# Twenty-two idle matrix products ahead of the first transposes, and one memset that waits for the normalised pieces

**Profiler page.** How to read it: one execution, slowest core, us unless ns; L and a number is a source line. 1 busy time by engine, 2 the same in 40 slices (tenths; PEclk the granted TensorE clock), 3 DMA queues, 4 the chain that set the end, 5 groups by cost and what they waited for, 6 DMA issues and landing times.

```text
span 574.4 us, 12829 instructions
## 1 busy us (share of the span) xinstructions
PE 523.2 (91%) x4012; PEld 245.4 (43%) x4066; DVE 472.4 (82%) x862; ACT 453.2 (79%) x950; POOL 335.4 (58%) x688
## 2 busy tenths in 40 slices
PE   2557899998999999999999999999999999999894
PEld 1242435443354435453455435543454434443332
DVE  5789898988987998979987998889887899789524
ACT  1342698888988898889888898889887888788882
POOL 4353387266853586467756686468657555564651
PEclk9866799998999999999999999999999999999998
DMA  5493134030520343030610243031601202010000
GB/s 183 124 278 93 43 129 122 3 85 2 178 73 2 85 142 109 3 100 11 209 36 21 83 166 86 1 102 44 195 15 44 62 13 75 1 63 1 3 19 38
DMA packets 41300, 43.70 MB, mean 76 GB/s; under 512 B 2064, under 2 KB 39440, under 8 KB 41232
## 3 DMA queue, kind: packets, MB, share of 16 engines
q1 hardware_dynamic: 40944, 42.34, 24.7%
q10 hardware_dynamic: 288, 0.53, 0.3%
HBM read 21.50 MB, written 20.97 MB: 74 GB/s over the span
## 4 chain that ended last, share of the span: by engine, by line
PE 74%; ACT 10%; issue 7%; DVE 6%; POOL 1%; DMA 1%; POOLq 0%; ACTq 0%; DVEq 0%
PE pv_ps L835 21%; PE s_ps L802 19%; PE st_ps L816 19%; PE mix_ps L730 5%; ACT probs L679 5%; PE mix_ps L781 3%; DVE tops L1026 2%; PE mix_ps L744 2%; ACT diag L650 2%; ACT top_t L664 1%; PE mix_ps L775 1%; POOL probs L1183 1%; PE st_ps L744 1%; ACT sums_t L686 1%; PE mix_ps L764 1%
## 5 line engine op out<-in xcount | busy, mean ns | idle before, releaser
L679 ACT ACTIVATE probs<-st_ps 128x512 f32<-128x512 f32 (+2 forms) x624 | 318.5, 571 | 63.0 <-PE st_ps L816 54.7
L1026 DVE TENSOR_REDUCE tops<-s_ps 128x1 f32<-128x512 f32 (+4 forms) x496 | 293.5, 631 | 46.7 <-PE s_ps L802 41.3
L802 PE MATMUL s_ps<-k_op,q_op 96*128 96x128 bf16 (+3 forms) x1152 | 232.5, 280 | 17.6 <-DMA k_op<-split_dram 5.3
L816 PE MATMUL st_ps<-q_op,k_op 128*128 128x512 bf16 (+3 forms) x714 | 206.7, 326 | 3.6 <-ACT probs L679 3.0
L1183 POOL TENSOR_SCALAR_AFFINE_SELECT probs<-probs 128x128 f32<-128x128 f32 (+2 forms) x368 | 128.9, 368 | 88.9 <-ACT probs L679 87.3
L835 PE MATMUL pv_ps<-probs,v_op 128*32 128x512 f32 (+3 forms) x1536 | 160.6, 498 | 0.8 <-POOL probs L1183 0.6
L816 PEld LDWEIGHTS st_ps<-q_op,k_op 128*128 128x128 bf16 x768 | 69.3, 98 | 150.7 <-ACT probs L679 110.7
L802 PEld LDWEIGHTS s_ps<-k_op,q_op 96*128 96x128 bf16 x1152 | 98.4, 99 | 69.0 <-DVE tops L1026 21.1
L650 ACT ACTIVATE diag<-s_ps 128x512 f32<-128x512 f32 x128 | 77.5, 606 | 11.2 <-PE s_ps L802 11.2
L1035 DVE TENSOR_REDUCE tops<-diag 128x8 f32<-128x1024 f32 x64 | 77.5, 1210 | 0.7 <-POOL diag L1141 0.5
L1141 POOL TENSOR_SCALAR_AFFINE_SELECT diag<-diag 128x1024 f32<-128x1024 f32 x64 | 69.9, 1093 | 13.0 <-ACT diag L650 12.5
(11 more groups left out here) (111 smaller groups left out, 420.7 us busy)
## 6 DMA issues: line engine op xcount, KB each, us to landing
split_dram<-qk_p SPq DMA_DIRECT2D x36, 384.0 KB, 3.4
q_op<-split_dram SPq DMA_DIRECT2D x32, 288.0 KB
k_op<-split_dram SPq DMA_DIRECT2D x32, 288.0 KB
out<-y SPq DMA_DIRECT2D x8, 256.0 KB, 2.0
split_dram<-qk_p SPq DMA_DIRECT2D x6, 288.0 KB, 4.4
split_dram<-probs SPq DMA_DIRECT2D x6, 288.0 KB, 3.9
x_all<-x SPq DMA_DIRECT2D x3, 512.0 KB, 6.7
split_dram<-qk_p SPq DMA_DIRECT2D x6, 96.0 KB, 2.1
```

What stands on the lines that cost most here:

```text
L679: act.activation(probs[:, buffer(n, t, RING, NAU), 0:w], st_ps[:, buffer(n, t, STBANKS, NAU), 0:w], ACT.Exp, scale=SCALE)\
L802: mm = pe.matmul(s_ps[:, buffer(n, t, SBANKS, NSU), c * w:(c + 1) * w], q_op[0:MROW, t % OPS, h, P * i:P * (i + 1)], k_op[0:MROW, t % OPS, ...
L816: mm = pe.matmul(st_ps[:, buffer(n, t, STBANKS, NAU), c * nq:(c + 1) * nq], k_op[:, t % OPS, h, P * kb:P * (kb + 1)], q_op[:, t % OPS, h, ...
L1026: dve.tensor_reduce(tops[:, half, i % 4, heads[0]:heads[-1] + 1, slot], s_ps[:, buffer(n, t, SBANKS, NSU), 0:len(heads) * nk * P].rearrang ...
```

**Starting point.**

| what | value |
|---|---|
| time, median of three | 574.38 us |
| profiled execution: its own time, its span | 576.25 us, 574.4 us |
| busy: PE, DVE, ACT, POOL | 523.2 (91%), 472.4, 453.2, 335.4 us |
| granted TensorE clock, mean; 10 to 20 us; 34 to 36 us; 40 to 42 us | 0.967; 1.00; 0.50; 1.00 |
| PE busy in 0 to 5 us, in 5 to 10 us | 0.00, 0.37 us |
| identity ready: start and length of the cast to `identb` (POOL) | 1.59, 0.29 us |
| first copy of a transposed piece, `xn_t` (ACT) | 11.43 us, 0.58 long |
| low part of piece 1 (DVE, two products) | 22.59 us, 1.47 long |
| load of the first `q_op`, `k_op` issued; first scores | 21.92 and 22.31; 26.78 us |

**Computes.**

```python
xn = (x - mean(x)) / sqrt(var(x) + 1e-5)
q, k, v = split(xn.reshape(b, c, 16, 8) @ Wqkv + bqkv)           # per head
att = softmax((q @ k.T / sqrt(8)) * tril(ones(c, c), k=-1))       # masked scores are 0, not -inf
s = (att @ v) @ Wr + br
g = silu(fp8(clip(xn / input_scale)) * input_scale @ (weight_fp8 * weight_scale).T + bias)
out = x + s * g
```

**Modification.** PE runs 22 products of the bf16 identity with itself, repeated over 512 columns, into the first bank of the scores, as soon as the identity is there, and waits until the last is done. Nothing reads their result. The third memset of the first set of operands, which came right behind the second, now waits until eight blocks (two pieces) of `xn` are written.

```diff
+WARM = 22
...
         @block.tensor
         def _(pe):
             pe.wait_ge(S["pool_const"], 3)
+            wide = identb[:, :].rearrange("p (n k) -> p n k", n=1).to_broadcast([P, PB, P])
+            for n in range(WARM):
+                mm = pe.matmul(s_ps[:, 0, :].rearrange("p (n k) -> p n k", n=PB), identb[:, :], wide, start=True, stop=True)
+            mm.then_inc(S["warm_done"], 1)
+            pe.wait_ge(S["warm_done"], 1)
...
                 pool.memset(k_op[64:128, mine, :, :].bitcast(F32), 0.0).then_inc(S["zeros_set"], 1)
                 pool.wait_ge(S["zeros_set"], first + 1)
+                if first == 0:
+                    pool.wait_ge(S["xn_ready"], 2 * PB)
                 pool.memset(k_op[MROW:MROW + NP3, mine, :, :].bitcast(F32), TWO_ONES).then_inc(S["rows_set"], 1)
                 pool.wait_ge(S["rows_set"], 2 * first + 2)
```

More of the change, by code:

```diff
@@ L394, in small_bank @@
             return pv_ps[:, :] if kind == "xt" and p == 1 else mix_ps[:, :]
-        for name in """waited x_loaded0 x_loaded1 x_loaded2 x_loaded3 x_loaded4 early_loaded late_loaded
+        for name in """waited warm_done x_loaded0 x_loaded1 x_loaded2 x_loaded3 x_loaded4 early_loaded late_loaded
                 stats_done mean_done norm_ready sqrt_done setup_dve
```

**Effect.** Run time went down by 0.68%.

The changed kernel took 570.96 us, the median of five runs (570.48 to 571.41), against 574.63 us for the kernel before in the same comparison (573.87 to 576.8): 3.67 us less, a ratio of 0.9932 with a 95% interval of 0.9917 to 0.9947. The forecast was 569.8 us and a range of 567.6 to 572.4.

The account below looks back on a forecast made before the run. The prediction took the first 24 us as a serial chain that nothing overlaps. Memset 1.5 us plus clock 3.0 us gave 4.5 us, from 574.4 to 569.8 us, range 567.6 to 572.4 us.

Parts of the forecast that it names:

- The memset, 1.5 us: In the serial start, moving POOL's third memset behind both normalised pieces frees 1.49 us of DVE's statistics chain.
- That the start was at the low level: PE's transposes at the start, 0.27 us each, were read as 1.2 GHz despite the profile's granted 1.00.
- When the idle products end: PE's idle products start at about 1.9 us and, if the clock rises halfway, end near 9 us, in time.
- That the first copy waits for the second square root: At the start, the first copy off PE waits for that square root anyway, until near 9.9 us.
- The clock's term, 3.0 us: q and k passes at 2.4 GHz save 1.9 us in each of pieces 0 and 1; 3.0 counted, some hidden.
- That the start moves all the rest: Nothing overlaps the first 24 us, so what is saved there should move the whole rest forward, 4.5 us in sum.
- The strongest way to the other side: Rival at the start: idle products stay slow until 11.4 us, transposes 1.8 us late, about 576 us; slower given 0.03.

**Why the prediction was right, and which term was too large.**

The change made the kernel 3.67 us faster (570.96 against 574.63 us) because the serial start got shorter in two places. An instruction of VectorE (DVE) no longer waits out a memset of GpSimd (POOL), which is worth about 1.5 us; and the matrix products of q and k run at TensorE's high level from the first one on, which gives the rest, about 2.2 us. In the two profiled executions nothing behind the start takes any of it back. The forecast was 569.8 us, from 1.5 and 3.0 us (574.4 less 4.5 is 569.9, not 569.8).

**The memset, 1.5 us: right.** The prediction read 1.49 us from a `tensor_scalar` of four columns that took 1.66 us beside the memset and 0.17 us elsewhere. With the wait of the memset alone the instruction took 0.17 us and the kernel 573.11 us, 1.52 us less. What it did not see is that only some forms wait: with the memset left where it was and the two instructions written as `scalar_tensor_tensor`, DVE took 0.16 us for each beside the running memset, and the kernel 570.95 us, the same as with the change.

**That the start was at the low level, though the profile has a granted clock of 1.00 there: right.** The prediction took it from the time of the transposes. In the kernel before, the four passes of piece 0 (the first 512 tokens; a pass is one q or k product over 512 columns) took 3.78 us, and in the changed one 1.99 us, 0.95 and 0.50 us each. The trace's list of clock changes says the same: its first entry is a rise to 1.00, at 21.29 us in the kernel before and at 4.92 us with the change. The 1.00 ahead of it stands for no entry, and was not on record as the prediction has it.

**When the idle products end: right, by a small margin.** About 9 us was forecast, from 0.43 us a product at the low level and 0.21 at the high; they took these times, the clock rose after seven of the 22, and they ended at 8.32 us in the profile of the change. That the first copy waits for the second square root until about 9.9 us held too: it started at 9.99 us. In six executions of other kernels that begin with the same products, these took 6.88 to 7.79 us instead of 6.38. At 7.70 us the copy of the first transposed piece started at 10.39 us instead of 9.99, so there the products had become a wait themselves. With 8 instead of 22 they did nothing at all: the passes of piece 0 took 3.73 us and the kernel 573.1 us.

**The clock's term, 3.0 us: too large.** The prediction gave 1.9 us to the four passes of piece 0 and 1.9 us to those of piece 1 (the next 512 tokens), and took 0.8 us off for work that would hide a part. Measured, the clock's share is about 2.2 us: 3.67 us for the whole change less the 1.52 us of the memset alone. The first 1.9 us held nearly (3.78 less 1.99 is 1.79 us). The second was read from one execution, which took 576.25 us where the median was 574.38. In two further executions of the kernel before (573.62 and 574.67 us) the first two passes of piece 1 took 1.12 us without any idle product, against 2.07 in the first. There the clock had risen at 14.99 and 16.73 us, ahead of those passes; in the first execution it rose at 21.29 us, behind them. The last bf16 parts of piece 1 were ready at 24.06, 21.62 and 22.25 us in the three, and at 18.75 with the change: 5.3, 2.9 and 3.5 us. Against the first execution, 5.3 less 1.5 us is all of the 3.8 us, so on balance nothing was hidden there. No row bore out the 0.8 us that were taken off, and that they brought the forecast nearer to the measured time was luck. The idle products alone measured 1.36 us (573.27 us, a ratio of 0.9974, 0.9958 to 0.999); the three intervals are wide enough that the two halves may simply add up.

The Trainium skill, page TensorE: Matmul & The Clock Gate, section What's actually happening, says that the point at which products become fast differs from run to run of the same kernel. The traces agree: the clock rose at 14.99, 16.73 and 21.29 us in three executions of the kernel before, and at 4.92 to 7.77 us in seven that begin with the same 22 idle products. This is why a term of this kind should be read from several executions.

**That the start moves all the rest: right.** The time less the start of the first copy of `sums_t` (a tile that ScalarE writes at the end of the first half step, at 87.94 us in the kernel before) is 488.31 us in the profiled execution of before and 488.32 in that of the change.

**The strongest way to the other side** was that the clock would not rise on these products and the transposes would come 1.8 us late, at about 576 us. It did not happen: the idle products became fast at 4.90 us. Its price was too high by the rows themselves: in the kernel before, the first copy started 0.71 us after the transposes had ended, so of the 1.8 us only about 1.1 would have reached it.

**What to carry to other kernels.**

Where a short DVE instruction takes as long as a POOL instruction beside it still has to run, look at its form: moving the POOL work to a stretch in which DVE runs other forms, or writing the DVE instruction in a form that does not wait, came to the same here (570.96 and 570.95 us). Moving the other two sets of memsets in the same manner brought 566.21 us, and with it running 30 more idle products in the next gap of PE 564.72 us (a ratio of 0.9802 to the kernel before, 0.9773 to 0.983); with one idle product behind each unit of the first scores as well, 563.0 us (0.9792, 0.9767 to 0.9816). Idle products paid here only where PE sets the pace right behind them: the same 30, with DVE still in the way, left the time at 570.72 us. A term for the clock at the start wants several executions of the kernel before: one alone gave 3.8 us where about 2.2 were measured.

**What the runs showed of the hardware that was not expected.**

- The granted clock that the profile shows is 1.00 from the start of the span until 18.57 us (24.70 us in the kernel before), while passes of q and k in that stretch take 0.95 us in one execution and 0.5 in another. The trace's list of clock changes begins with a rise to 1.00, at 4.92 us with the change and at 21.29 us in the kernel before. Ahead of that entry the shown 1.00 is not a record, and the length of the passes tells the level.
- Of DVE's forms, `tensor_scalar` (1.66 and 1.74 us instead of 0.17), a cast (1.43 instead of 0.15) and two copies (1.96 instead of 0.42) wait for a POOL memset; `scalar_tensor_tensor` took 0.16 us beside one.
- The executions of the kernel before differ by up to 3.5 us (573.43 to 576.9 us). In the three that were profiled (573.62, 574.67 and 576.25 us) all of the difference stems from the first 88 us, and the clock rose at 14.99, 16.73 and 21.29 us.
